# Slot layer: alpha in one tile, output product on 64 rows, both biases in the slot values, input division on ScalarE, another order

**Profiler page.** One profiled execution on the slowest core, in us unless ns is written; L12 is line 12 of the kernel. 1 busy time (PEld: TensorE's weight loads), 2 busy tenths in 40 slices (PEclk: granted clock), 3 DMA queues, 4 the chain that ended last, 5 costly groups with the idle time before them and its releaser, 6 DMA issues. The chain is left out here.

```text
span 1789.2 us, 51162 instructions
## 1 busy us (share of the span) xinstructions
PE 1636.3 (91%) x17566; PEld 1173.8 (66%) x17566; DVE 1374.2 (77%) x3280; ACT 974.4 (54%) x2049; POOL 943.1 (53%) x1202
## 2 busy tenths in 40 slices
PE   2799999999999999998699999999999976999997
PEld 1566666666666666666477777777777754666664
DVE  4688898899899988998356666666666644898996
ACT  1355555555555555554356565655555643777774
POOL 2355555554555455545336666666666662445544
PEclk9899999999999999999799999999999986999999
DMA  5655445544555455444200000000000000000001
GB/s 102 81 86 92 83 79 87 89 82 79 89 87 82 82 86 87 84 78 71 90 26 16 16 12 17 12 18 12 18 12 18 7 2 0 25 30 35 29 29 42
DMA packets 124322, 92.63 MB, mean 52 GB/s; under 512 B 34849, under 2 KB 122850, under 8 KB 124258
## 3 DMA queue, kind: packets, MB, share of 16 engines
q1 hardware_dynamic: 124258, 91.80, 28.2%
HBM read 23.06 MB, written 8.39 MB: 18 GB/s over the span
## 5 line engine op out<-in xcount | busy, mean ns | idle before, releaser
L1201 POOL TENSOR_SCALAR_AFFINE_SELECT probs_t<-probs_t 128x512 f32<-128x512 f32 x256 | 185.9, 740 | 219.3 <-ACT probs_t L890 218.9
L1665 DVE TENSOR_REDUCE c_neg_max<-score_banks 128x16 f32<-128x2048 f32 x64 | 146.7, 2292 | 180.0 <-PE score_banks L1446 180.0
L1774 POOL TENSOR_SCALAR_AFFINE_SELECT c_probs_t<-c_probs_t 128x512 f32<-128x512 f32 x256 | 154.9, 639 | 12.9 <-ACT c_probs_t L1594 12.9
L1594 ACT ACTIVATE c_probs_t<-score_banks 128x512 f32<-128x512 f32 x256 | 131.8, 601 | 32.9 <-PE score_banks L1472 32.9
L560 PE MATMUL score_banks<-xn_t,w_qk_a 128*128 128x256 f32 x512 | 134.0, 396 | 0.7 <-ACT xn_t L799 0.7
L1785 POOL TENSOR_TENSOR c_scaled<-c_normed,gamma 128x512 f32<-128x512 f32 x32 | 40.8, 1275 | 139.5 <-DVE c_normed L1648 139.5
L1469 PE MATMUL score_banks<-c_q_f,c_k_z 32*128 32x128 f32 x2048 | 105.9, 305 | 6.8 <-DVE c_neg_max L1665 2.3
L709 PE MATMUL bank<-probs_t,v_heads 128*32 128x128 f32 x2048 | 109.0, 285 | 2.7 <-POOL probs_t L1201 0.8
L1469 PEld LDWEIGHTS score_banks<-c_q_f,c_k_z 32*128 32x128 f32 x2048 | 91.7, 187 | 26.7 <-DVE c_neg_max L1665 17.4
L1038 DVE TENSOR_REDUCE neg_max<-score_banks 128x4 f32<-128x512 f32 x128 | 87.7, 685 | 18.7 <-PE score_banks L621 18.6
L560 PEld LDWEIGHTS score_banks<-xn_t,w_qk_a 128*128 128x128 f32 x512 | 92.1, 195 | 10.2 <-ACT xn_t L799 1.1
(11 more groups left out here) (266 smaller groups left out, 4691.9 us busy)
## 6 DMA issues: line engine op xcount, KB each, us to landing
q_stack<-qk_part SPq DMA_DIRECT2D x192, 128.0 KB, 3.5
k_stack<-qk_part SPq DMA_DIRECT2D x192, 128.0 KB, 4.6
c_ctx_in<-in_ctx SPq DMA_DIRECT2D x32, 256.0 KB, 2.7
out<-y SPq DMA_DIRECT2D x32, 256.0 KB, 2.1
x_sb<-in_x SPq DMA_DIRECT2D x30, 256.0 KB, 2.7
rq_stack<-lat_part SPq DMA_DIRECT2D x192, 32.0 KB, 2.4
rk_stack<-lat_part SPq DMA_DIRECT2D x192, 16.0 KB, 2.0
w_ih<-in_ffn_w_ih SPq DMA_DIRECT2D x1, 768.0 KB, 5.1
```

The costliest lines, as they stand in the source:

```text
L1201: nc.gpsimd.affine_select(out=pt[:], in_=pt[:], pattern=[[0, 4], [1, 128]], compare_op=ALU.is_ge, fill=0.0, base=-1 if local else 0, chann ...
L1594: nc.scalar.activation(probs_t[tt][:, 4 * g:4 * g + 4, :].rearrange("p j q -> p (j q)"), score_banks[:, g, :], ACT.Exp, scale=SCALE).then_ ...
L1665: nc.vector.tensor_reduce(neg_max[:, tt, :], all_scores, AX.X, ALU.max, negate=True).then_inc(max_done, 1)
L1774: nc.gpsimd.affine_select(out=heads, in_=heads, pattern=[[0, 4], [1, 128]], compare_op=ALU.is_ge, fill=0.0, base=0, channel_multiplier=-1) ...
```

**Old kernel.**

| what | us |
|---|---|
| median of three runs | 1791.38 (1791.11 to 1792.02) |
| the profiled execution: own time, span | 1790.94, 1789.2 |
| start of one gelu to start of the next, in the slot stage (1667.14 to 1675.47) | 8.33 |
| first and last start of the 32 writes of y | 1533.5, 1785.9 |
| stretch 1600 to 1650 (50 us): busy TensorE, VectorE, ScalarE, GpSimd | 46.75, 45.27, 36.29, 25.68 |
| VectorE, mean of one: division gi, negation neg_top, n_in, bias add of the slot values | 0.484, 0.310, 0.425, 0.409 |
| VectorE, mean of one: w_sum, w_inv; marking, twice each a load and a replacement | 0.148, 0.164; 0.077, 0.203 |
| ScalarE, mean of one: tanh n_out, copy gi_t, copy alpha_t (128x256), table load | 0.416, 0.404, 0.391, 1.283 |
| TensorE, the output product of a step (four instructions) | 1.03 |
| GpSimd, mean of one: x plus the output bias | 1.292 |
| granted TensorE clock from 1520 to 1750 | 1.00 |

**Computes.**

```python
logits = (gelu(concat(x, slot_mean) @ w1.T + b1) @ w2.T + b2) / (abs(tau) + 0.1)
vals, idx = top_k(logits, 8)
alpha = sum(softmax(vals)[..., None] * one_hot(idx, 64), axis=-2)     # (b, t, s)
gi = einsum('bts,btd->bsd', alpha, x) / (alpha.sum(axis=1) + 1e-8)[..., None]
r, z, n = GRU gates of gi and of the fixed slots                      # sigmoid, sigmoid, tanh
S_new = (1 - z) * n + z * slots
out = einsum('bts,bsd->btd', alpha, S_new @ wv.T + bv) @ wo.T + bo
x + out                                                               # x is normalised on the way in
```

**Modification.** Alpha is held as 128 x 2 x 64 with no zeros, and transposed in one piece together with the slot inputs, into their bank. The output product contracts over 64 slots for each sequence, on rows 0 to 63 and 64 to 127 of the array, into two banks. Both biases are added with the slot values (every token's alpha sums to one), so GpSimd no longer adds a bias to x, and y is read from x itself. The division of the slot inputs is done by ScalarE on the way out of PSUM, the negation of the top value by GpSimd. The logits share the hidden layer's bank. Output moves to the fifth step of a pair, and the order in the step is another on TensorE, ScalarE, VectorE and GpSimd.

```diff
-    alpha_all = sb("alpha", [128, 2, 2, PS])
-    alpha = [alpha_all[:, i, :, :] for i in range(2)]
-    alpha_t = [sb(f"alpha_t{i}", [128, 2, 128]) for i in range(4)]
+    alpha = [sb(f"alpha{i}", [128, 2, SLOTS]) for i in range(2)]
+    alpha_t = [sb(f"alpha_t{i}", [128, 128]) for i in range(4)]
...
-            nc.vector.tensor_copy(b_vo[:], bank[6][:, 0:D]).then_inc(prep_v, 1)
-            dve.wait_ge(prep_v, 19)
+            nc.vector.tensor_tensor(b_all[:], bank[6][:, 0:D], w.b_o[:], ALU.add).then_inc(prep_v, 1)
...
-    tr_bank, hid_bank, logit_bank, in_bank, gate_bank, new_bank, out_bank = (
-        bank[0], bank[1], bank[2], bank[3], bank[4:6], bank[6], bank[7])
+    tr_bank, hid_bank, out_bank, gate_bank, new_bank, in_bank = (
+        bank[0], bank[1], bank[2:4], bank[4:6], bank[6], bank[7])
+    logit_bank = hid_bank[:, PT:PT + 2 * SLOTS]
...
-    LAST = 4
+    LAST = 5
...
             def slot_inputs(at):
                 pe.wait_ge(alpha_ready, at.count(2, 2))
                 wait(pe, giT_ready, at.count(1, 0))
+                wait(pe, alphaT_ready, at.count(1, 0))
                 for tt in range(2):
                     half = slice(SLOTS * tt, SLOTS * tt + SLOTS)
-                    mm = pe.matmul(in_bank[half, 0:XW], alpha[at.par][:, tt, half], xn[at.off % BY][:, tt, :],
+                    mm = pe.matmul(in_bank[half, 0:XW], alpha[at.par][:, tt, :], xn[at.off % BY][:, tt, :],
                                    start=True, stop=True, skip_group_check=True)
                 mm.then_inc(in_filled, 1)
...
             def hidden(at):
                 pe.wait_ge(xnT_ready, at.count(1, 1))
                 wait(pe, hid_ready, at.count(1, 0))
+                wait(pe, logit_ready, at.count(1, 0))
...
-            def transpose_alpha(at):
-
-                wait(pe, y_ready, at.count(1, -2))
-                for tt in range(2):
-                    mm = pe.transpose(out_bank[:, 128 * tt:128 * tt + 128], alpha[at.par][:, tt, :], ident[:])
-                mm.then_inc(alphaT_filled, 1)
-
             def transpose_inputs(at):
-                pe.wait_ge(in_step, at.count(3, 3))
+                pe.wait_ge(gi_ready, at.count(1, 1))
                 for c in range(C):
-                    mm = pe.transpose(in_bank[:, PS * c:PS * c + PS], gi[:, 128 * c:128 * c + 128], ident[:])
-                mm.then_inc(giT_filled, 1)
+                    pe.transpose(in_bank[:, PS * c:PS * c + PS], gi[:, 128 * c:128 * c + 128], ident[:])
+                pe.transpose(in_bank[:, 2 * PS:3 * PS], alpha[at.par][:].rearrange("p t n -> p (t n)"),
+                             ident[:]).then_inc(giT_filled, 1)
             def give_out(at):
                 pe.wait_ge(val_ready, at.count(1, 1))
-                later = 3 if at.back(-2).real else 2 if at.back(-1).real else 1
-                pe.wait_ge(alphaT_ready, at.count(1, later))
-                for tt in range(2):
-                    mm = pe.matmul(out_bank[:, D * tt:D * tt + D], alpha_t[at.off % BY][:, tt, :], slot_val[:],
+                pe.wait_ge(alphaT_ready, at.count(1, 1))
+                wait(pe, y_ready, at.count(1, 0))
+                for tt in range(2):
+                    half = slice(SLOTS * tt, SLOTS * tt + SLOTS)
+                    mm = pe.matmul(out_bank[tt][:, 0:D], alpha_t[at.off % BY][half, :], slot_val[half, :],
                                    start=True, stop=True, skip_group_check=True)
                 mm.then_inc(out_filled, 1)
             def step(at):
-                for back, what in ((2, slot_inputs), (1, route), (0, transpose_x), (4, transpose_slots),
-                                   (2, transpose_alpha), (2, transpose_inputs), (0, hidden), (4, slot_values),
-                                   (2, gates), (4, give_out)):
+                for back, what in ((1, route), (0, transpose_x), (5, give_out), (2, slot_inputs), (4, transpose_slots),
+                                   (0, hidden), (2, transpose_inputs), (4, slot_values), (2, gates)):
...
             def copy_alpha(at):
-                act.wait_ge(alphaT_filled, at.count(1, 1))
+                act.wait_ge(giT_filled, at.count(1, 1))
                 wait(act, out_filled, at.count(1, 1 - BY))
-                nc.scalar.activation(alpha_t[at.off % BY][:].rearrange("p t n -> p (t n)"), out_bank[:, 0:256],
+                nc.scalar.activation(alpha_t[at.off % BY][:], in_bank[:, 2 * PS:3 * PS],
                                      ACT.Copy).then_inc(alphaT_ready, 1)
+
+            def scale_inputs(at):
+                act.wait_ge(in_step, at.count(2, 2))
+                wait(act, giT_filled, at.count(1, 0))
+                nc.scalar.activation(gi[:], in_bank[:, 0:D], ACT.Copy, scale=w_inv[:, 0:1]).then_inc(gi_ready, 1)
...
-                for back, what in ((3, gates), (0, copy_xn), (4, copy_slots), (2, copy_alpha),
-                                   (2, copy_inputs), (3, candidate), (1, exp), (0, gelu)):
+                for back, what in ((3, gates), (0, copy_xn), (4, copy_slots), (2, scale_inputs), (3, candidate),
+                                   (2, copy_inputs), (2, copy_alpha), (1, exp), (0, gelu)):
...
             def mean_inputs(at):
                 dve.wait_ge(in_filled, at.count(1, 1))
                 nc.vector.tensor_scalar(w_sum[:], in_bank[:, D:XW], 1e-8, None, ALU.add).then_inc(in_step, 1)
-                dve.wait_ge(in_step, at.count(3, 1))
+                dve.wait_ge(in_step, at.count(2, 1))
+                wait(dve, gi_ready, at.count(1, 0))
                 nc.vector.reciprocal(w_inv[:], w_sum[:]).then_inc(in_step, 1)
-                dve.wait_ge(in_step, at.count(3, 2))
-                wait(dve, giT_filled, at.count(1, 0))
-                nc.vector.tensor_scalar(gi[:], in_bank[:, 0:D], w_inv[:, 0:1], None, ALU.mult).then_inc(in_step, 1)
             def slot_values(at):
                 dve.wait_ge(val_filled, at.count(1, 1))
                 wait(dve, out_filled, at.count(1, 0))
-                nc.vector.tensor_tensor(slot_val[:], new_bank[:, 0:D], b_vo[:], ALU.add).then_inc(val_ready, 1)
+                nc.vector.tensor_tensor(slot_val[:], new_bank[:, 0:D], b_all[:], ALU.add).then_inc(val_ready, 1)
...
             def route_mark(at):
                 dve.wait_ge(top_ready, at.count(1, 1))
-                nc.vector.tensor_scalar(neg_top[:], top[:, :, 0], -1.0, None, ALU.mult).then_inc(negtop_ready, 1)
+                dve.sem_inc(dve_turn, 1)
...
             def output(at):
                 dve.wait_ge(out_filled, at.count(1, 1))
-                dve.wait_ge(xb_ready, at.count(1, 1))
                 wait(dve, stored[at.par], at.turn(16, 0))
-                nc.vector.tensor_tensor(y[at.par][:], out_bank[:].rearrange("p (t d) -> p t d", t=2), x_bias[:],
-                                        ALU.add).then_inc(y_ready, 1)
+                nc.vector.tensor_tensor(y[at.par][:], score_banks[:, 2:4, 0:D],
+                                        x_sb[:, bass.ds(at.row, 2), :], ALU.add).then_inc(y_ready, 1)
...
-                routed, fed, updated, given = (at.back(k) for k in (1, 2, 3, 4))
+                routed, fed, updated, renewed, given = (at.back(k) for k in (1, 2, 3, 4, 5))
                 if norms:
                     dve.wait_ge(ln_step, following.count(2, 1))
                     dve.wait_ge(xn_ready, at.count(1, 1))
-                if fed.real:
-                    mean_inputs(fed)
+                if updated.real:
+                    gates(updated)
                 if routed.real:
                     route_logits(routed)
                 if norms:
                     norm_moments()
+                if routed.real:
+                    dve.wait_ge(logit_ready, routed.count(1, 1))
+                    dve.sem_inc(dve_turn, 1)
+                    route_top(routed)
+                if fed.real:
+                    mean_inputs(fed)
+                if routed.real:
+                    route_mark(routed)
+                if given.real:
+                    output(given)
                 if updated.real:
                     candidate(updated)
-                if routed.real:
-                    dve.wait_ge(logit_ready, routed.count(1, 1))
                 if at.real and second.real:
                     dve.wait_ge(ln_step, following.count(2, 2))
                     norm_stats(second)
-                if routed.real:
-                    route_top(routed)
-                    route_mark(routed)
-                if given.real:
-                    slot_values(given)
                 if norms:
                     norm_scale(following)
                 if updated.real:
                     new_slots(updated)
+                if renewed.real:
+                    slot_values(renewed)
                 if routed.real:
                     route_weights(routed)
-                if fed.real:
-                    gates(fed)
-                if given.real:
-                    output(given)
...
-            def bias_x(at):
```

(52 more changed lines are left out.)

**Effect.** Change in run time: +0.64%.

| | before | after |
|---|---|---|
| median us | 1791.24 | 1802.58 (1801.29 to 1803.38) |
| ratio | 1 | 1.0064, 95% interval 1.0052 to 1.0076 |
| span of the profiled execution | 1789.2 | 1801.4 |
| first and last start of gelu's 32 activations | 1502.05, 1758.4 | 1502.2, 1770.5 |
| start of one gelu to the next, an ordinary step | 8.34 | 8.72 |

The change makes the kernel 0.64% slower, 11.3 us. In the two traces gelu's first start differs by 0.1 us, the last by 12.1 us and the end by 12.2 us: all of it arises between the first gelu and the last, nothing in the drain.

The account below looks back on a forecast made before the run. The prediction took a loop through TensorE, VectorE and ScalarE as the bound: 2.23, 1.97, 1.12 and 3.66 us make 8.98, about 8.6 after overlap. At +0.25 us over 32 steps, +8 us, it forecast 1799 us, range 1780 to 1808.

Parts of the forecast that it names:

- The engines get lighter and the loop longer: Slot stage: less busy time on VectorE and TensorE, but a longer loop through ScalarE; +0.25 us over 32 steps, +8 us.
- The stretch from gelu's end to the end of the slot inputs: TensorE's part of the loop: logits product, transposes of x, output product and slot inputs, 2.23 us.
- The whole loop: Slot stage, gelu through TensorE, VectorE and ScalarE to the next gelu: 8.98 us, about 8.6 after overlap of neighbours.
- VectorE's part: In the loop: sum and reciprocal, marking the chosen, writing y and making n_in, 1.97 us.
- ScalarE's at 1.12: In the loop behind n_in: tanh, the copy of the inputs and the copy of alpha, 1.12 us.
- the two loads, exp and gelu: End of the loop on ScalarE: table load for exp, exp, load for gelu and gelu, 3.66 us.
- The engines' gain: Slot stage: about 0.8 us off VectorE and 0.5 off TensorE; by busy time alone a step of about 7.4 us.
- Fill and drain: Start and end of the slot stage's pipeline: zero, since the added step only splits a serial chain.
- What the forecast had for the other side: Sum, marking and y overlap TensorE better, loop under the engines' load: step near 8.0 us, 1781 us; faster 0.29.

**Why the prediction was right, and where its terms were off.**

**The main cause.** The slowdown, 11.3 us (1791.2 to 1802.6), is made by the new order of the work in a step, not by the parts of the change. With all parts and the order of before the kernel took 1775.4 us, 0.85% under the kernel before. In the new order gelu of one step must end before TensorE does the logits product; behind that stand the transposes of x, the output product and the slot inputs, then on VectorE the sum of alpha, the marking of the chosen slots, the output y and the input of the candidate's tanh (n_in), then tanh and two copies on ScalarE, and only then the table load, exp, the second load and the next gelu. That loop takes 8.73 us in the trace, while the step before took 8.34. TensorE is idle 1.00 us of it, waiting for gelu. Of the 12.0 us that the stretch from the first gelu to the last grew by, 9.7 are this longer step and 2.3 a longer fill.

**The engines get lighter and the loop longer, was the forecast.** That held, and three moves in the changed kernel, each with unchanged work, show the loop: moving the alpha copy behind gelu took 0.16 us off the step (1798.2 us), moving n_in ahead of y 0.32 (1793.8 us), moving the output product behind the slot inputs 0.32 (1793.7 us). The first two together gave 0.49 (1789.6 us); the 14 us from there to the parts in the old order are not shared out among single moves. A second chain shows in the traces of these runs, on TensorE through the hidden layer to the transposes of the inputs; it is why taking 0.60 us of y out of the loop gave no more than 0.32. Adding work to the loop while unloading ScalarE, by dividing on VectorE, cost 0.46 (1816.2 us).

**The stretch from gelu's end to the end of the slot inputs, put at 2.23 us.** Too small: 2.43 us to the sum of alpha on VectorE. From the transposes of x to the output product it took 0.53 where 0.44 was put, for the output product 0.63 where 0.58 was put, and from the start of the slot inputs to the sum 0.71 where 0.65 was put. Ahead of the weight loads of the output product the trace after has 0.17 us of issue, ahead of those of the slot inputs 0.33 us; why these gaps stand there was not tested. The output product itself fell from 1.03 to 0.70 us. The Trainium skill ("TensorE: Matmul & The Clock Gate", section "Part 3: Packing small matmuls — row/col tiling") says that small products in different row groups run at the same time; the trace agrees in that 0.70 us for the same columns is less than 1.03, though it is more than half of it.

**The whole loop, put at 8.98 us by durations and at 8.6 with some 0.4 off for overlap.** VectorE's part was put at 1.97 and took 1.76, ScalarE's at 1.12 and took 0.87; the two loads, exp and gelu were put at 3.66 and took 3.67. So the pieces as listed lose 0.46 by overlap, about what was allowed; the 0.4 had been carried over from a single pair of neighbours on VectorE, so that it came so near is in part luck. It is TensorE's 0.20 that the sum lacked, 8.73 instead of 8.6. The step grew by 0.38 us where 0.25 was forecast.

**The engines' gain, put at a step of 7.4 us by busy time alone, with 0.5 us off TensorE and 0.8 off VectorE, 0.31 of it the negation and 0.48 the division.** With the old order and all the parts the step was 7.90, not 7.4. TensorE was still busy 7.60 us of each step there (mean of four, from 1594.63 to 1626.50), against 7.83 in the kernel before, and 7.72 in the changed kernel: it got lighter by 0.1 to 0.2, not by 0.5. (The working was off as well: 93% of 8.33 us less 0.5 is 7.25.) In the old order moving the negation saved 0.12, and moving the division nothing, since VectorE waits for GpSimd ahead of n_in, 1.01 us instead of 0.52. A larger gain was missed: with GpSimd's addition of the bias to x gone, normalising x took 0.64 us from its start to that of the next operation instead of 0.98.

**Fill and drain, put at zero.** The drain was: 0.1 us. The fill was not. Of the gaps between gelu's first starts one is 9.99 us after and 7.70 before; over the first four the difference is 2.3 us. TensorE had the lower of its two clock levels, 1.2 GHz, for part of that gap in both kernels (granted on average 0.62 from 1508 to 1516 before and 0.59 after), and the hidden layer took 2.01 us there before and 2.08 after, against 1.03 at the full clock after the change. Before, it stood behind the transposes that ScalarE waits for; now it stands ahead of them:

```profile
1512.01 2.08 PE L2016 MATMUL score_banks<-f_xn_t,w 128*128 128x256 f32 x4
...
1513.87 0.63 PE L2035 MATMUL bank<-ident,gi 128*128 128x128 f32 x2
...
1514.76 0.38 ACT L2098 ACTIVATE gi_t<-bank 128x256 f32<-128x256 f32 x1 [1.77 <-PE bank L2036]
```

Before, in the same place:

```profile
1511.82 0.63 PE L2038 MATMUL score_banks<-ident,gi 128*128 128x128 f32 x2
...
1512.29 2.01 PE L2012 MATMUL score_banks<-f_xn_t,w 128*128 128x256 f32 x4
1512.49 0.38 ACT L2095 ACTIVATE gi_t<-score_banks 128x256 f32<-128x256 f32 x1
```

With all parts in the old order this gap of gelu's starts was 7.66 us, so the order made it; that the hidden layer's place is the whole of it is read from the timeline and was not tested. The sum: 2.3 us once in the fill, the other 9.7 us in 27 later steps (8.76 against 8.40 on average, the turns of the program's loop included).

**What the forecast had for the other side,** 1781 us with a step near 8.0 if the loop stayed under the engines' load, did not come about in this order. With the order of before the step was 7.90 us and the time 1775.4 us.

**What to carry to other kernels.**

In a software pipeline over in-order engines, follow one result once around through every engine's program order until it comes back to itself; where that sum is above the busiest engine's time, an engine made lighter elsewhere buys nothing, and an operation put on the loop or taken off it changes every step, until another chain is the longest (here 0.32 of y's 0.60 us). Here the parts were worth 16 us and the order took 27. A new order and new parts are best measured apart.

**What the runs showed of the hardware.**

- VectorE's normalising of x (128x256, SBUF to SBUF) slows down beside GpSimd. The medians of one, from 1600 to 1700: 405 ns in the changed kernel with n_in put ahead of y, where it starts near the end of GpSimd's h_n, and 614 ns in the changed kernel, where it starts 0.05 us behind the start of h_n, with single ones up to 828 ns. In these two kernels both operations are the same; only their starts differ. The changed kernel:

```profile
1652.95 0.73 POOL L2286 TENSOR_TENSOR h_n<-slot,n_out 128x256 f32<-128x256 f32 x1 [1.01 <-ACT n_out L2117]
1653.00 1.15 DVE L2146 TENSOR_SCALAR f_xn<-x_sb,f_moments,f_rstd 128x256 f32 x2
```

  and with n_in ahead of y:

```profile
1656.91 0.73 POOL L2286 TENSOR_TENSOR h_n<-slot,n_out 128x256 f32<-128x256 f32 x1 [0.42 <-ACT n_out L2117]
...
1657.56 0.73 DVE L2146 TENSOR_SCALAR f_xn<-x_sb,f_moments,f_rstd 128x256 f32 x2
```

  The pair of operations takes 1.15 us beside GpSimd and 0.73 with 0.08 us of overlap; GpSimd's own time does not change. The Trainium skill ("GPSIMD Engine Reference", section "8. Key points") has GpSimd share its SBUF interfaces with VectorE, with contention for VectorE's instructions in a 2-port mode or with two SBUF inputs; the trace agrees by these 0.42 us for this operation, which has one tensor as input. In which mode it ran no trace shows.

- A switch of ScalarE's table costs what its load takes and nothing beside it: in the changed kernel the alpha copy ends at 1653.31, the load runs from 1653.33 to 1654.61 and exp starts at 1654.63, so no more than 0.04 us is lost. The Trainium skill ("ScalarE: Activation LUTs", section "What ACT_TABLE_LOAD costs") gives 1283 ns for the load and another 1380 ns for a drain; the first figure is that of the traces, the second shows in none of these runs.
